# A four-layer graph network: score factors moved into the attention stage, part of an ELU moved ahead, a matrix sum split by column block

### What does this kernel compute?

```python
h = jnp.maximum(_layernorm(x, axis=-1), 0.0)
x = x + _L0_gnn_ref(h, adj, ...)   # attention, 16 heads, then @ W_out + b_out, elu
...
x = x + _L1_gnn_ref(h, adj, ...)   # attention, 8 heads, elu, then four dense layers
...
x = x + _L2_gnn_ref(h, adj, ...)   # 4-bit quantised product with a weight, then adj @ support
...
x = x + _L3_gnn_ref(h, adj, adj)   # Coefficient2 @ normalised (A + A.T)/2 + I, then @ x
...
# attention, both layers: scores are a row term plus a column term
e = jax.nn.leaky_relu(e_src[:, :, None] + e_dst[:, None, :], ALPHA)
e = jnp.where(adj[None] > 0, e, NEG)
att = jax.nn.softmax(e, axis=-1)
h = jnp.einsum('hnm,hmd->hnd', att, Wh)
h = jax.nn.elu(h)
...
# last layer
adj = adjacent_mat((A_c + A_c.T) * 0.5)
y = Coefficient2 @ adj
y = y @ x
```

### What was edited?

It does four things. The `factors` block is gone: its instructions stand at the head of `attend`, without the block ends around them, and the load of the first row terms is waited for there; the second head's load is issued when the first has landed. In the last head of the second attention, ScalarE multiplies 12 tiles of the finished seven heads by the inverted sums (84 small instructions), and does exponential and ReLU of the ELU for the first 4 tiles, with VectorE doing the mixing and the combining; `late` then treats only the last head's 64 columns of these 4 tiles, transposes them into four separate banks, and has no GpSimd work. The column sums of S for the last four tiles are issued one slot earlier, and the diagonal is written into S at the end of `late` instead of the start of `propagate`. GpSimd no longer sums all of S ahead; for each block of columns it does an addition and a subtraction, where it did one subtraction.

```diff
 def attend(nc, k, i):
         @block.sync
         def _(sp):
+            sp.wait_ge(k.a_out[i], 16 * (NC if split else 1))
+            for h in range(2):
+                sp.dma_start(abc[h][:], k.a_dram[h:h + 1, :].to_broadcast([P, N])).then_inc(a_in[h], 16)
+                sp.wait_ge(a_in[h], k.a_loads[i] + 16)
...
+            def scaled(t):
+                for h in range(H - 1):
+                    a = k.V[:, t, h * DH:(h + 1) * DH]
+                    last = act.activation(a, a, ACT.Copy, scale=k.den[:, t, h:h + 1])
+                last.then_inc(o_scaled, 1)
+
+            def elu(t):
+                a = k.V[:, t, 0:KEPT]
+                act.wait_ge(o_mixed, t + 1)
+                act.activation(ev[:, t, 0:KEPT], a, ACT.Exp).then_inc(o_exp, 1)
+                act.wait_ge(o_exp, t + 1)
+                act.activation(a, a, ACT.Relu).then_inc(o_rect, 1)
...
+            if split:
+                act.wait_ge(den_turned, 2)
+                for t in range(SCALED):
+                    if t == EARLY + 2:
+                        for u in range(EARLY):
+                            elu(u)
+                    scaled(t)
...
             def finish(h):
+                if split:
+                    for t in range(EARLY):
+                        a = k.V[:, t, 0:KEPT]
+                        dve.wait_ge(o_scaled, t + 1)
+                        dve.scalar_tensor_tensor(a, k.meanV[:, 0:KEPT], k.ecol[:, t:t + 1], a, ALU.mult, ALU.add).then_inc(o_mixed, 1)
+                    for t in range(EARLY):
+                        dve.wait_ge(o_rect, t + 1)
+                        dve.scalar_tensor_tensor(ev[:, t, 0:KEPT], ev[:, t, 0:KEPT], 1.0, k.V[:, t, 0:KEPT], ALU.min, ALU.add)
                 for b in range(BG):
                     evict(h, b)
...
 def late(nc, k):
-        @block.gpsimd
-        def _(pool):
-            pool.wait_ge(a_made, OWN)
-            for t in range(OWN, NT):
-                divided(pool, t)
...
+            last_head(0, FIRST)
+            dve.wait_ge(o_ready, 1)
+            for t in range(FIRST):
+                a = k.V[:, t, KEPT:D]
+                dve.scalar_tensor_tensor(a, k.meanV[:, KEPT:D], k.ecol[:, t:t + 1], a, ALU.mult, ALU.add).then_inc(a_made, 1)
+            last_head(FIRST, SCALED)
+            dve.wait_ge(r_made, FIRST)
+            ev = k.e[:].rearrange("p (s n) -> p s n", s=FIRST)[:, :, KEPT:D]
+            dve.scalar_tensor_tensor(ev, ev, 1.0, k.V[:, 0:FIRST, KEPT:D], ALU.min, ALU.add).then_inc(en_made, FIRST)
...
-            degrees = {NT + 3: degree_guard, NT + 5: degree_root, NT + 6: degree_factors}
+            degrees = {NT + 2: degree_guard, NT + 4: degree_root, NT + 5: degree_factors, NT + 7: diagonal}
...
 def propagate(nc, k):
                 if r == 1:
-                    pool.tensor_tensor(col[s % 2][:].bitcast(I32), src[:].bitcast(I32)[:, :, ds(t * 32, 32)],
-                                       E[:, :, ds(t * 32, 32)].to_broadcast([P, NT, 32]), ALU.subtract).then_inc(c_made, 1)
+                    dst = col[s % 2][:].bitcast(I32)
+                    pool.tensor_tensor(dst, src[:].bitcast(I32)[:, :, ds(t * 32, 32)], k.AT8[:].bitcast(I32)[:, :, ds(t * 32, 32)],
+                                       ALU.add).then_inc(c_half, 1)
+                    pool.wait_ge(c_half, t + 1)
+                    pool.tensor_tensor(dst, dst, E[:, :, ds(t * 32, 32)].to_broadcast([P, NT, 32]), ALU.subtract).then_inc(c_made, 1)
                     return
...
-            pool.wait_ge(diag_made, 2)
-            for t in range(NT):
-                summed(t)
-            pool.wait_ge(s8_made, NT)
...
-            dve.tensor_scalar(I20[:], k.ident[:], 2 * EDGE, None, ALU.mult).then_inc(diag_made, 1)
-            dve.wait_ge(diag_made, 1)
-            cells = k.S8[:].rearrange("p t n -> p (t n)")
-            body = cells[:, 0:(NT - 1) * (N + P)].rearrange("p (t n) -> p t n", n=N + P)[:, :, 0:P]
-            dve.tensor_tensor(body, body, I20[:].unsqueeze(1).to_broadcast([P, NT - 1, P]), ALU.max)
-            dve.tensor_tensor(k.S8[:, NT - 1, N - P:N], k.S8[:, NT - 1, N - P:N], I20[:], ALU.max).then_inc(diag_made, 1)
```

More of the change, by code:

```diff
@@ L137, in prepare @@
             sem(f"s_{n}") for n in ("a8_made", "marked", "g_done", "e_taken", "g_taken", "adj_turned", "adj_taken"))
-        folded, w1_in, a_out = (sem(f"s_{n}") for n in ("folded", "w1_in", "a_out"))
+        folded, w1_in = (sem(f"s_{n}") for n in ("folded", "w1_in"))
         stats, stats_in, ln, sd_made = (sem(f"s_{n}") for n in ("stats", "stats_in", "ln", "sd"))
@@ L317, in group @@
                     pe.wait_ge(v_taken, 2 * t)
-                    last = pe.transpose(psR[0:H, 0, :], k.sc[:, t - 1, 0:H], k.ident[:])
+                    last = pe.transpose(psR[0:H, 0, :], k.sc[0][:, t - 1, 0:H], k.ident[:])
                 if t < NT:
@@ L411 @@
 LN_STEPS = 6
[L414 to L474, removed]
@@ L498, in by_row @@
         return [(c, t) for c in range(NT - last) for t in range(NT)] + [(c, t) for t in range(NT) for c in range(NT - last, NT)]
+    EARLY, SCALED = 4, 12
+    KEPT = (H - 1) * DH
     def parts(h):
@@ L519, in attend @@
         ps = pb(f"att_ps{i}", [P, 8, BANK])
+        scratch = raw[:].rearrange("p t s w -> p (t s w)")
+        f_b, f_t, f_u, f_v = (scratch[:, NT * H * j:NT * H * (j + 1)].rearrange("p (t h) -> p t h", t=NT) for j in range(4))
+        fp, fm = sb(f"fp{i}", [P, H], F32), sb(f"fm{i}", [H, 1], F32)
+        fmd, fmb = sb(f"fmd{i}", [H, H], F32), sb(f"fmb{i}", [P, 1, H], F32)
+        psX, psM = ps[0:H, 6, 0:P], ps[:, 6, P:P + H]
+        f_max, f_turned, f_all, f_in, f_step, f_exp, f_rows = (
+            sem(f"f_{n}{i}") for n in ("max", "turned", "max_all", "max_in", "step", "exp", "row_exp"))
+        A, B = k.sc[i][:, :, 0:H], k.sc[i][:, :, H:2 * H]
         act_cmp, dve_cmp, cut, pos_made = (sem(f"{n}{i}") for n in ("act_cmp", "dve_cmp", "cut", "pos_made"))
@@ L523, in attend @@
         evicted, merged, den_made = sem(f"evicted{i}"), sem(f"merged{i}"), sem(f"den_made{i}")
+        bias_made, cc_made, rc_made = (sem(f"{n}{i}") for n in ("bias_made", "cc_made", "rc_made"))
+        den_turned, o_scaled, o_mixed, o_exp, o_rect = (sem(f"{n}{i}") for n in ("den_turned", "o_scaled", "o_mixed", "o_exp", "o_rect"))
+        ev = k.e[:].rearrange("p (s n) -> p s n", s=EARLY)
         v_scaled, v_hi, v_lo, v_made, v_pad = (sem(f"{n}{i}") for n in ("v_scaled", "v_hi", "v_lo", "v_made", "v_pad"))
@@ L566, in compare @@
                 last.then_inc(act_cmp, 1)
+            act.wait_ge(f_step, 1)
+            for q, scale in enumerate((1.0, SLOPE)):
+                act.activation(k.cc[:, q, :, 0:H], f_b, ACT.Exp, scale=scale).then_inc(f_exp, 1)
+            act.wait_ge(f_step, 5)
+            for q, t in enumerate((f_u, f_v)):
+                act.activation(k.rc[:, :, 2 * q, 0:H], t, ACT.Exp).then_inc(f_rows, 1)
+            def scaled(t):
[9 more added lines that the diff above has]
+                act.activation(a, a, ACT.Relu).then_inc(o_rect, 1)
             for h in range(H):
@@ L665, in merge, with invert, finish @@
                 dve.tensor_tensor(k.den[:, ts, h:h + 1], raw[:, ts, 0, DH:W], raw[:, ts, S - 1, DH:W], ALU.add).then_inc(den_made, 1)
-            def finish(h):
+            def invert(h):
                 dve.wait_ge(den_made, h)
                 d = k.den[:, :, 0:h]
-                dve.reciprocal(d, d).then_inc(den_made, 1)
+                dve.reciprocal(d, d).then_inc(den_turned, 1)
                 if split:
-                    dve.wait_ge(den_made, h + 1)
-                    dve.tensor_tensor(d, d, k.ecol[:, NT:2 * NT].unsqueeze(2).to_broadcast([P, NT, h]), ALU.mult)
+                    dve.wait_ge(den_turned, 1)
+                    dve.tensor_tensor(d, d, k.ecol[:, NT:2 * NT].unsqueeze(2).to_broadcast([P, NT, h]), ALU.mult).then_inc(den_turned, 1)
+            def finish(h):
+                if split:
[6 more added lines that the diff above has]
+                        dve.scalar_tensor_tensor(ev[:, t, 0:KEPT], ev[:, t, 0:KEPT], 1.0, k.V[:, t, 0:KEPT], ALU.min, ALU.add)
                 for b in range(BG):
@@ L679, in finish @@
                 merge(h, slice(TB * BG - TB, NT), h + BG, BG * H)
+            dve.tensor_reduce(fp[:], B.rearrange("p t h -> p h t"), AXX, ALU.max).then_inc(f_max, 1)
+            dve.tensor_copy(k.bc[:, 0, :, 0:H], B)
+            dve.tensor_scalar(k.bc[:, 1, :, 0:H], B, -1.0, None, ALU.mult).then_inc(bias_made, 1)
             if split:
                 dve.memset(vf[:, :, :, W:WP], 0.0).then_inc(v_pad, 1)
+            dve.wait_ge(f_turned, 1)
+            dve.tensor_reduce(fm[:], psX, AXX, ALU.max).then_inc(f_max, 1)
+            dve.wait_ge(f_max, 2)
+            dve.tensor_scalar(fmd[:], k.ident[0:H, 0:H], fm[:], None, ALU.mult).then_inc(f_max, 1)
+            dve.wait_ge(f_all, 1)
+            dve.tensor_copy(fmb[:, 0, :], psM).then_inc(f_in, 1)
+            dve.wait_ge(f_in, 1)
+            step = Chain(dve, f_step)
```

(100 more changed lines are left out.)

34 lines of the change are left out of this document (17 added, 17 removed).

### What does the profiler show before the change?

How to read it: one execution, slowest core, us unless ns; L and a number is a source line. 1 busy time by engine, 2 the same in 40 slices (tenths; PEclk the granted TensorE clock), 3 DMA queues, 4 the chain that set the end, 5 groups by cost and what they waited for, 6 DMA issues and landing times. The chain is left out here.

```text
span 1340.3 us, 42420 instructions
## 1 busy us (share of the span) xinstructions
PE 1253.7 (94%) x19442; PEld 982.0 (73%) x19442; DVE 945.8 (71%) x1301; ACT 830.2 (62%) x785; POOL 110.3 (8%) x101
## 2 busy tenths in 40 slices
PE   5995999999999989999789999996999997999998
PEld 4885999999999984667689999995454443444443
DVE  6767999999999978655888888876656695121111
ACT  4776999999999923555799998952574334000000
POOL 0000000000000004320000000002200151111000
PEclk9997999999999999999889999997999998999999
DMA  9853010101010101100110010104400000000111
GB/s 350 295 180 130 34 66 34 66 34 66 34 66 34 34 24 58 40 32 18 66 34 36 35 35 35 35 4 134 158 1 0 1 1 1 0 0 0 47 39 39
DMA packets 25529, 76.98 MB, mean 57 GB/s; under 512 B 2912, under 2 KB 5856, under 8 KB 20224
## 3 DMA queue, kind: packets, MB, share of 16 engines
q1 hardware_dynamic: 25360, 74.40, 15.7%
HBM read 61.61 MB, written 12.78 MB: 55 GB/s over the span
## 5 line engine op out<-in xcount | busy, mean ns | idle before, releaser
L565 ACT ACTIVATE neg<-abc,bc 128x2048 int8<-128x2048 f32 x289 | 550.5, 1988 | 2.4 <-PEq L417 1.5
L752 PE MATMUL att_ps<-pair,AT 128*128 128x66 f16 x4096 | 370.9, 193 | 10.1 <-DVE pair L609 7.7
L752 PEld LDWEIGHTS att_ps<-pair,AT 128*128 128x128 fp8e4 x4096 | 368.8, 98 | 11.1 <-DVE pair L609 7.8
L754 PE MATMUL att_ps<-pair,neg 128*128 128x132 f16 x4096 | 371.0, 221 | 0.0
L754 PEld LDWEIGHTS att_ps<-pair,neg 128*128 128x128 fp8e4 x4096 | 369.7, 97 | 0.0
L748 PE MATMUL att_ps<-pair,pos 128*128 128x66 f16 x4096 | 262.5, 193 | 4.5 <-DVE pos L648 3.0
L748 PEld LDWEIGHTS att_ps<-pair,pos 128*128 128x128 fp8e3 (+1 forms) x4096 | 261.1, 97 | 6.4 <-issue 3.9
L748 PE MATMUL att_ps<-pair,neg 128*128 128x66 f16 x4096 | 262.5, 194 | 1.2 <-issue 1.2
L748 PEld LDWEIGHTS att_ps<-pair,neg 128*128 128x128 fp8e3 (+1 forms) x4096 | 261.3, 98 | 0.5 <-issue 0.5
L645 DVE TENSOR_TENSOR neg<-neg,AT 128x2048 int32<-128x2048 int32 (+1 forms) x104 | 220.4, 2120 | 5.9 <-ACT neg L565 5.8
L635 DVE TENSOR_SCALAR neg<-abc,bc 128x2048 uint8<-128x2048 f32 x95 | 120.3, 1279 | 0.0
(11 more groups left out here) (218 smaller groups left out, 1536.7 us busy)
## 6 DMA issues: line engine op xcount, KB each, us to landing
abc<-a_dram SPq DMA_DIRECT2D x24, 1024.0 KB, 4.7
abc<-in_adj SPq DMA_DIRECT2D x8, 1024.0 KB, 8.0
stage<-in_adj SPq DMA_DIRECT2D x8, 1024.0 KB, 7.5
X<-in_x SPq DMA_DIRECT2D x4, 1024.0 KB, 14.9
a_dram<-a SPq DMA_DIRECT2D x16, 256.0 KB, 6.6
x_dram<-x1b SPq DMA_DIRECT2D x16, 256.0 KB, 2.0
X<-x_dram SPq DMA_DIRECT2D x4, 1024.0 KB, 10.8
S<-a_dram SPq DMA_DIRECT2D x4, 1024.0 KB, 15.5
```

The costliest lines, as they stand in the source:

```text
L565: last = act.activation(neg[:, c, :].bitcast(I8), abc[h % 2][:], ACT.Sign, bias=k.bc[:, 0, c, h:h + 1])
L752: pe.matmul(ps[:, bank, o:o + 2 * W], k.AT8[:, c, cols].bitcast(FP8), pair[b][:, c, 0].rearrange("p l w -> p (l w)"), start=first, stop=la ...
L754: last = pe.matmul(ps[:, bank, o:o + 4 * W], neg[:, c, cols].bitcast(FP8), pair[b][:, c, 1:3].rearrange("p s l w -> p (s l w)"), start=Fal ...
```

### How fast was the old version?

| what | value |
|---|---|
| median of 3 runs | 1342.53 us (1341.96 to 1344.69) |
| profiled execution, its own time | 1342.12 us |
| its span in the profile | 1340.3 us |
| busy TensorE (matmul) | 1253.7 us, 94% of the span |
| busy VectorE | 945.8 us, 71% |
| busy ScalarE | 830.2 us, 62% |
| busy GpSimd | 110.3 us, 8% |
| `attend(0)` starts, by its first compare | 118.70 us |
| `attend(1)` starts, by its first compare | 646.61 us |
| `late` starts, by its first reciprocal | 923.43 us |
| `propagate` starts, by its first VectorE instruction | 1065.04 us |

### What happened to the run time?

The kernel now needs 1.2% less time.

The changed kernel takes 1328.39 us (median of four runs, 1326.88 to 1329.60) against 1343.05 us for the kernel before (median of four, one more than in the table above); the ratio is 0.9884, 95% interval 0.9864 to 0.9904. Its profiled execution took 1327.73 us, with a span of 1325.7 us in the profile, 14.6 us less than before.

The account below looks back on a forecast made before the run. TensorE was taken not to be the bound where the change acts, as it waits at four block starts; 1.8 + 0.7 + 7.3 + 7 - 0.5 - 1 = 15.3 us less gives 1327 us, between 1321 and 1333.

Parts of the forecast that it names:

- the start of the last block, `propagate`: Start of `propagate`: without GpSimd's sum and the diagonal, VectorE keeps up, TensorE becomes the bound; first column product about 7 us sooner.
- the opening of the late block: `late`, first reciprocal to first dense product: most work moves into the last head, 8.5 us stay of 15.8, 7.3 less.
- ScalarE's 84 small instructions: Last head of the second attention: ScalarE's added small instructions should just fit before the last eviction.
- the first: At four block starts TensorE waits, and every wait that goes there shifts all that follows.
- The merger of the factor stage into the attention block: Starts of both attentions: first compare needs only stored row terms and one load; 1.8 us less, then 0.7 us.
- The diagonal at the end of the late block: End of `late`: writing the diagonal there gives back about 0.5 us.
- The opening of the column products: Column blocks in `propagate`: two GpSimd instructions each; only the first block after the opening is late, by about 1 us.

### Why was the prediction right, and which of its terms were not?

The forecast was 1327 us, 15.3 us less; 1328.39 us came, 14.66 us less. The main cause is the start of the last block, `propagate`, and it was forecast as it happened: VectorE no longer holds up TensorE there. From the block's first matmul to its first product with a cut block of columns (the first column product) 47.73 us passed, of which TensorE was busy 40.3; now it is 40.14 us. Before, VectorE spent 2.6 us on the diagonal at the start of the block, GpSimd then summed S for 20.53 us, and beside the sum VectorE's 128x4 steps took 1.2 us. Timeline of the kernel before:

```profile
1065.30 2.16 DVE L1560 TENSOR_TENSOR S<-S,I 128x1920 uint8<-128x1920 uint8 x1
...
1067.74 20.53 POOL L1471 TENSOR_TENSOR S<-S,AT 128x512 int32<-128x512 int32 x16 [120.79 <-DVE S L1561]
...
1112.76 16.68 PE L1523 MATMUL late_ps<-V,col 128*128 128x512 f16 x64 [7.42 <-DVE V L1576]
```

and of the kernel after, two of the same 128x4 steps and the same products:

```profile
1066.59 0.16 DVE L405 TENSOR_TENSOR sd<-sd,rv 128x4 f32<-128x4 f32 x1
...
1066.79 0.17 DVE L406 TENSOR_SCALAR sd<-sd 128x4 f32<-128x4 f32 x1
...
1099.12 14.26 PE L1575 MATMUL late_ps<-V,col 128*128 128x512 f16 x64
```

The kernel before shows both lengths itself: in the second norm, after the sum had ended, its steps took 0.17 us too. Not only the small steps were slow beside the sum: four additions of 128x512 took 6.6 us together, against 2.7 us now, so VectorE lost 5.8 us in the first norm's small steps and 3.9 us in these additions. With the whole sum put back alone, the steps took 1.2 us again and the first column product came at 45.04 us: 4.9 of the 7.6 us are the sum's. The other 2.7 us are put down to the diagonal, which no run puts back alone: it held up VectorE's first step by 1.9 us, and the sum that waited for it fell on more of VectorE's later work. The forecast said about 7.

The Trainium skill ("SBUF — State Buffer", section "Who interferes with whom") says that a VectorE instruction with two inputs in SBUF, the on-chip memory of the tiles, contends with a GpSimd instruction that reads it, and that one with at most one such input, outside certain modes, does not. The trace agrees in part: with the sum put back, the reciprocal with one input stayed at 0.18 us, and the two products of two tensors right after it took 0.66 and 1.19 us, the second about one GpSimd instruction (20.09 us for 16, 1.26 us each). The tensor-scalar step behind them has one input and took 1.20 us as well; no run here shows in which mode it ran.

The second largest part is the opening of the late block, where a term was mis-sized. The forecast put the block's first dense product 8.5 us after its first reciprocal instead of 15.8 us; it came after 10.64 us. The estimate counted the small instructions and the transposes, and not that the fifth tile's transposes stand ahead of the first dense product in TensorE's program and wait for ScalarE. With these transposes put behind it, the product started after 7.84 us. The forecast also said that ScalarE's 84 small instructions would just fit before the last eviction. They did not: 42 of them took 10.11 us, 0.24 us each, and the late block began 2.61 us after the start of the last sum instead of 1.66. Timeline of ScalarE in the changed kernel's last head:

```profile
898.30 10.14 ACT L534 ACTIVATE V<-V,den 128x64 f32<-128x64 f32 x42 [7.18 <-DVE den L657]
...
913.47 10.11 ACT L534 ACTIVATE V<-V,den 128x64 f32<-128x64 f32 x42
```

They end at 923.58 us, the last sum at 922.72. Of the 7.3 us forecast for this part, 4.2 us came: 5.14 of a shorter opening, less 0.95 of a later start. With the whole of it undone the kernel took 1331.86 us, and from the last sum to the end of the late block 5.6 us more passed.

GpSimd had a hand in this opening too, which the forecast did not name. Before, it divided twelve tiles there, and VectorE's mixing steps took 1.51 us beside it, against 0.75 us ahead of it. Timeline of the kernel before:

```profile
924.67 0.75 DVE L1134 SCALAR_TENSOR_TENSOR V<-meanV,ecol,V 128x512 f32<-128x512 f32 x1
...
930.93 16.01 POOL L1109 TENSOR_TENSOR V<-V,den 128x512 f32<-128x512 f32 x12 [316.74 <-DVE V L1134]
...
932.39 1.51 DVE L1134 SCALAR_TENSOR_TENSOR V<-meanV,ecol,V 128x512 f32<-128x512 f32 x1 [0.94 <-POOL V L1109]
```

The changed kernel has no division on GpSimd, and the same steps take 0.74 us. No run takes the divisions off GpSimd alone, so their share of the 5.14 us stays open.

The step that failed outright is the first: that every wait taken away at a block start shifts all that follows. The merger of the factor stage into the attention block was put at 2.5 us. At the two starts it brought 1.59 and 0.23 us, and 0.53 us went back in the first attention's first head, into which two multiplications moved: some 1.3 us in all. With the stage put back apart, the first attention started 1.58 us later and took 381.06 instead of 381.59 us, and the second started 0.55 us later: 1.6 us. VectorE bounds that head: TensorE waited 2.48 us for a mask cut in it, against 1.33 us with the stage apart. Another 0.80 us went in the first attention's last head, where the change, in an edit that is not among the four things listed, places the 1.65 us reciprocal of the sums ahead of the last mask cuts; TensorE waited 0.65 us for such a cut there. With the reciprocal alone put back behind the cuts, the first attention took 380.79 us. No term of the sum stands for this.

Two terms that were put as costs brought none. The diagonal at the end of the late block was to cost 0.5 us; it ended at 1058.34 us, before TensorE's last product there, at 1058.68, and cost nothing. The opening of the column products was to cost 1 us; the wait for the third column block did come, 1.43 us, but the stretch became 0.96 us shorter (15.70 against 16.66 us). Before, TensorE came to it after 7.42 us of idling and had a mean granted clock of 0.83, a mixture of its two levels, 1.2 and 2.4 GHz; now it comes without a gap and has 1.00, and its 64 matmuls take 14.26 instead of 16.68 us. Window of the kernel before:

```profile
1112.76:1129.42 16.66, 16.66 (x64) 6.80 (x65) 6.43 (x19) 6.58 (x10) 1.26 (x1) 0.83 0.00 1
```

One gain was not in the sum at all: the column sums of the last four tiles, one slot earlier in the late block. Put back alone, with the steps that hang on them, they made the tail of that block (from the second output of its last tokens on) 3.5 us longer, of which 1.85 us are surely theirs and the rest a stretch at the lower clock, which also appears in runs with the sums in front. Of the 1.85 us, 0.35 were the diagonal, which then ended after TensorE's last product: it costs nothing only where the steps ahead of it come early enough. From before to after, the tail became 2.47 us shorter.

Last, `middle`, the block between the attentions, in which the change only moves one copy and drops the wait for a store at its end, took 1.42 us longer. In both profiles TensorE idles 2.5 us in it, at about 529 us; afterwards the clock stayed at 1.00 before the change and fell after it. The windows from 530 to 535 us, of the kernel before:

```profile
530.00:535.00 5.00, 3.30 (x14) 1.98 (x15) 3.50 (x7) 3.21 (x6) 2.46 (x2) 1.00 0.07 27
```

and after:

```profile
530.00:535.00 5.00, 3.72 (x12) 2.68 (x13) 3.65 (x6) 3.52 (x6) 2.54 (x2) 0.66 0.14 52
```

Over all eight profiles this stage took 140.36 to 144.75 us. The changed kernel with only the column sums put back has the same `middle` and took the 140.36 us, so the change does not by itself cost this time; what decides it stays open.

So the largest term was right by its mechanism, but that the total came so close is luck, since errors offset each other: the factors 1.2 us short (1.3 instead of 2.5), the reciprocal 0.8 us, the late opening 3.1 us short, `middle` 1.4 us longer; against that 2.5 us from the tail of the late block, 0.5 us from the diagonal, 2.0 us in the opening and 0.6 us more at the start of `propagate`.

### What carries over to other kernels?

Before giving an idle engine a bulk job beside a chain of VectorE steps, look at what one of these steps takes while the job runs: here a GpSimd sum that was off the critical chain lengthened 128x4 steps from 0.17 to 1.2 us and so held up TensorE. A gain at the start of a block is worth what is left after the instructions that moved have found their new place; ask which engine bounds the place they went to, and what stands ahead of the awaited instruction in its engine's program. Close gaps of TensorE with work that must be done anyway, since the gap can cost a second time in a lower clock behind it.

### What did the runs show that was not expected?

TensorE's granted clock differs between runs of the same instructions behind the same gap: 2.53 and 2.54 us of idling were followed by a clock of 0.66 in one profile and 1.00 in another, and in the tail of the late block, behind gaps of 0.99 and 0.36 us, the same ten products took 2.32 us in the changed kernel and 3.67 and 3.97 us in two kernels that differ from it only far ahead of that place. Gains of 0.8 and 1.7 us, clear in their own stage (one run each), were mostly gone behind such stretches, and the whole time showed nothing of them.
